# Attention stage: another split of the normalisation and the score limits between VectorE and ScalarE

## What was changed

The root and its reciprocal become Ln and then Exp with scale -0.5, both on ScalarE, with the copy of the sums between them. VectorE now normalises only the four target tiles and computes `shift` = -mean/root for the four source tiles; ScalarE normalises those with four Identity activations, placed at the end of its turn. TensorE's transposes wait for both halves, and the gather waits for ScalarE's half. The score factor goes into the copy of Q and E as its square root (both are scaled), and the two limits of the score become one instruction.

```diff
@@ -1525,6 +1526,30 @@
                                                 bass.IndirectOffsetOnAxis(ap=idx[at.slot][:, u:u + 1], axis=0)).then_inc(s_gat[at.slot], 16)
             pipeline(pool, GR, 0, step)
 
+        def apply_half(v, me, T, at, C, shift, s_t, s_m, s_ca, s_c, reciprocal):
+
+            free(v, s_ca, at, 2)
+            if reciprocal:
+                T.invert(v, me, half_count(at), EP, 2 * GT)
+            else:
+                v.wait_ge(T.root_ready, half_count(at))
+            me.done(v.scalar_tensor_tensor(shift[at.pair()][:, :], T.mean[:, 0:GT], -1.0, T.rstd[:, 0:GT], ALU.mult, ALU.mult))
+            me.settle()
+            v.sem_inc(s_m, 1)
+            free(v, s_t, at, 2)
+            over = lambda what: what[:, GT:2 * GT].rearrange("p (u a) -> p u a", a=1).to_broadcast([EP, GT, D])
+            me.done(v.tensor_tensor(C[:, GT:2 * GT, :], U[:, bass.ds(GT * at.n, GT), 0:D], over(T.mean), ALU.subtract))
+            me.settle()
+            v.tensor_tensor(C[:, GT:2 * GT, :], C[:, GT:2 * GT, :], over(T.rstd), ALU.mult).then_inc(s_c, 1)
+            ready(v, s_c, at)
+
+        def src_half(act, T, at, X, C, shift, s_t, s_m, s_ca):
+            ready(act, s_m, at)
+            free(act, s_t, at, 2)
+            for u in range(GT):
+                last = act.activation(C[:, u, :], X[:, u, :], ACT.Identity, bias=shift[at.pair()][:, u:u + 1], scale=T.rstd[:, u:u + 1])
+            last.then_inc(s_ca, 1)
+
         def stats_both(v, me, T, at, src_rows):
 
             one = lambda u: src_rows[:, u, :] if u < GT else U[:, bass.ds(GT * at.n + u - GT, 1), 0:D].rearrange("p a d -> p (a d)")
@@ -1949,6 +1974,8 @@
             ROW = [sb(f"l3_row{k}", [EP, GE], I32, c) for k in range(R)]
             idx = [sb(f"l3_idx{k}", [EP, GT], I32, c) for k in range(R)]
             norm = [Norm(f"l3{k}", c, EP, 2 * GT) for k in range(2)]
+            shift = [sb(f"l3_shift{k}", [EP, GT], c=c) for k in range(2)]
+            s_m2, s_ca, s_ln = sem("l3_scales_ready"), sem("l3_src_normed"), sem("l3_logs_ready")
             pT = pb("l3_pt", [D, 3, 512], c)
             pKQEV = pb("l3_pk", [EP, 4, 512], c)
             pU = pb("l3_pu", [EP, 512], c)
@@ -1973,7 +2000,7 @@
 
                 @block.gpsimd
                 def _(pool):
-                    gather_src(pool, X, out, idx, s_staged, s_c, s_gat)
+                    gather_src(pool, X, out, idx, s_staged, s_ca, s_gat)
 
                 @block.scalar
                 def _(act):
@@ -1986,19 +2013,28 @@
                             ready(act, s_at, o)
                             act.activation(HT[o.pair()][0:D, 2, :], pT[:, 2, 0:GE], ACT.Copy).then_inc(s_ah, 1)
                         if is_item(at, GR):
-                            norm[at.pair()].root(act, half_count(at), EP, 2 * GT)
+                            T = norm[at.pair()]
+                            act.wait_ge(T.var_ready, half_count(at))
+                            act.activation(T.w[:, 5, :], T.w[:, 4, :], ACT.Ln, bias=eps_col[0:EP, :], scale=1.0 / D).then_inc(s_ln, 1)
                         o = at.back(3)
                         if is_item(o, GR):
                             ready(act, s_u, o)
                             act.activation(U[:, bass.ds(GT * o.n, GT), :], by_tile(pU, WU), ACT.Copy).then_inc(s_uc, 1)
+                        if is_item(at, GR):
+                            T = norm[at.pair()]
+                            ready(act, s_ln, at)
+                            free(act, s_c, at, 2)
+                            act.activation(T.rstd[:, :], T.w[:, 5, :], ACT.Exp, scale=-0.5).then_inc(T.root_ready, 1)
                         o = at.back(2)
                         if is_item(o, GR):
                             ready(act, s_p, o)
                             free(act, s_sc, o, 1)
-                            act.activation(QE[:, :, :, :].rearrange("p a u d -> p a (u d)"), pKQEV[:, 1:3, 0:GT * D], ACT.Copy).then_inc(s_qe, 1)
+                            act.activation(QE[:, :, :, :].rearrange("p a u d -> p a (u d)"), pKQEV[:, 1:3, 0:GT * D], ACT.Copy, scale=math.sqrt(SCORE)).then_inc(s_qe, 1)
                             ready(act, s_sc, o)
                             free(act, s_u, o, 2)
                             act.activation(M[o.pair()][:, :, D:WU], SC[:, 0, :, :], ACT.Exp).then_inc(s_ex, 1)
+                        if is_item(at, GR):
+                            src_half(act, norm[at.pair()], at, X[at.slot], C[at.pair()], shift, s_t, s_m2, s_ca)
                     pipeline(act, GR, 3, step)
 
                 @block.tensor
@@ -2009,6 +2045,7 @@
                         o = at.back(1)
                         if is_item(o, GR):
                             ready(pe, s_c, o)
+                            ready(pe, s_ca, o)
                             free(pe, s_h, o, 1)
                             for h in range(2):
                                 for u in range(GT):
@@ -2076,7 +2113,7 @@
                             same_target(v, S[at.slot], ROW[at.slot], at.n).then_inc(s_same, 1)
                             landed(v, s_gat, at, 16 * GT)
                             stats_both(v, me, norm[at.pair()], at, X[at.slot])
-                            apply_both(v, me, norm[at.pair()], at, X[at.slot], C[at.pair()], s_t, s_c)
+                            apply_half(v, me, norm[at.pair()], at, C[at.pair()], shift, s_t, s_m2, s_ca, s_c, False)
                         o = at.back(2)
                         if is_item(o, GR):
 
@@ -2088,9 +2125,7 @@
                             me.done(v.tensor_reduce(SC[:, 1, :, :].rearrange("p u h -> p (u h)"), KQ[:, :, :].rearrange("p u (h d) -> p (u h) d", d=HD),
                                                     mybir.AxisListType.X, ALU.add))
                             me.settle()
-                            me.done(v.tensor_scalar(SC[:, 1, :, :], SC[:, 1, :, :], SCORE, 5.0, ALU.mult, ALU.min))
-                            me.settle()
-                            v.tensor_scalar(SC[:, 0, :, :], SC[:, 1, :, :], -5.0, None, ALU.max).then_inc(s_sc, 1)
+                            v.tensor_scalar(SC[:, 0, :, :], SC[:, 1, :, :], 5.0, -5.0, ALU.min, ALU.max).then_inc(s_sc, 1)
                     pipeline(v, GR, 3, step, me)
 
         carry_block(U, WU, "l3")
```

More of the change, by code:

```diff
@@ L1 @@
+import math
 from contextlib import ExitStack
```

## The program it belongs to

```python
h = jnp.maximum(_layernorm(x, axis=-1), 0.0)
Q_h = (h @ Wq + bq); K_h = (h @ Wk + bk); V_h = (h @ Wv + bv)      # (N, 8, 12)
E = edge_attr @ We + be
score = K_h[src] * Q_h[dst] / jnp.sqrt(12.0) * E
score = jnp.exp(jnp.clip(score.sum(-1, keepdims=True), -5.0, 5.0))
wV = segment_sum(V_h[src] * score, dst)
Z = segment_sum(score, dst)
x = x + wV / (Z + 1e-06)
```

## Baseline

| what | value |
|---|---|
| time, median of 3 (lowest to highest) | 3823.99 us (3817.24 to 3842.75) |
| profiled execution: its time, its span | 3844.71 us, 3843.0 us |
| busy in 3200 to 3300 us: PE, DVE, ACT, POOL | 82.86, 85.06, 65.91, 55.34 us of 100 |
| TensorE clock granted in that stretch | 0.85 of full speed |
| scores ready (`l_sc`, L2093), first and last of 50 | 3088.4 and 3513.7 us |

### One profiled run, no edit

One profiled execution on the slowest core, in us unless ns is written; L12 is line 12 of the kernel. 1 busy time (PEld: TensorE's weight loads), 2 busy tenths in 40 slices (PEclk: granted clock), 3 DMA queues, 4 the chain that ended last, 5 costly groups with the idle time before them and its releaser, 6 DMA issues. The chain is left out here.

```text
span 3843.0 us, 68774 instructions
## 1 busy us (share of the span) xinstructions
PE 2679.5 (70%) x16255; PEld 2067.9 (54%) x16255; DVE 2821.0 (73%) x10751; ACT 1552.5 (40%) x3221; POOL 2373.4 (62%) x1826
## 2 busy tenths in 40 slices
PE   6668888774999688888887677783444278886332
PEld 1256777663666565565654455553333277776221
DVE  8868888874788699999997799883444388885332
ACT  0012222221445588888886344441111066663000
POOL 3587777776888677774322555543556555552787
PEclk9877888876777799999998799995555588886555
DMA  9556666667333477777764677765777532221222
GB/s 320 163 104 129 132 130 132 123 118 67 78 77 71 143 226 219 222 223 211 208 202 142 183 221 225 214 180 162 205 208 207 151 81 73 74 74 36 61 62 46
DMA packets 575757, 566.81 MB, mean 147 GB/s; under 512 B 409420, under 2 KB 465158, under 8 KB 574851
## 3 DMA queue, kind: packets, MB, share of 16 engines
q1 hardware_dynamic: 359425, 393.50, 36.7%
q0 software_dynamic: 185600, 85.32, 13.1%
q10 hardware_dynamic: 30594, 86.60, 6.6%
HBM read 344.66 MB, written 259.93 MB: 157 GB/s over the span
## 5 line engine op out<-in xcount | busy, mean ns | idle before, releaser
L536 POOL DMA_INDIRECT x_table<-l_tot,l_to x200 | 403.8, 2019 | 127.1 <-DMA x_table<-l_tot,l_to 66.8
L1283 POOL DMA_INDIRECT edge_rows<-x_table,dst_i x200 | 242.7, 1214 | 282.3 <-SPq L1255 195.0
L1871 POOL DMA_INDIRECT out_dram<-edge_rows,end_i x200 | 239.1, 1196 | 246.1 <-issue 156.1
L1524 POOL DMA_INDIRECT l_x<-x_table,l_idx x200 | 254.0, 1270 | 218.6 <-issue 188.1
L639 PEld LDWEIGHTS l_plook<-deg_h,l_hot 128*125 128x125 f16 x3200 | 322.0, 154 | 96.9 <-issue 96.6
L639 PE MATMUL l_plook<-deg_h,l_hot 128*125 128x196 f16 x3200 | 331.0, 272 | 45.3 <-DVE l_sq L764 31.1
L1524 POOL DMA_INDIRECT l_x<-out_dram,l_idx x200 | 245.8, 1229 | 181.3 <-issue 173.5
L518 POOL DMA_INDIRECT l_x<-in_x_dram,dst_i x200 | 249.9, 1249 | 141.1 <-DMA l_x<-in_x_dram,dst_i 76.7
L967 POOL DMA_INDIRECT out_dram<-l3b_o,l3b_idx x200 | 241.9, 1210 | 117.6 <-issue 112.7
L1359 PE MATMUL n_pt<-ident,n_c 128*96 128x128 f32 x1566 | 208.9, 277 | 128.2 <-ACT n_c L1337 123.9
L1337 ACT ACTIVATE n_c<-n_x,n_shift,n_rstd 128x96 f32<-128x96 f32 (+1 forms) x783 | 290.1, 458 | 11.5 <-DVEq L1434 11.5
(11 more groups left out here) (280 smaller groups left out, 7526.1 us busy)
## 6 DMA issues: line engine op xcount, KB each, us to landing
n_x<-x_table SPq DMA_DIRECT2D x145, 384.0 KB, 3.2
x_table<-in_x_dram SPq DMA_DIRECT2D x16, 2343.8 KB
n_ag<-agg_table SPq DMA_DIRECT2D x97, 384.0 KB
x_table<-n_x SPq DMA_DIRECT2D x97, 384.0 KB
f_table<-n_f ACTq DMA_DIRECT2D x97, 384.0 KB, 3.8
agg_table<-zeros ACTq DMA_DIRECT2D x48, 768.0 KB, 4.7
l_row<-in_dst_dram SPq DMA_DIRECT2D x101, 244.1 KB
n2b_ft<-f_table SPq DMA_DIRECT2D x49, 384.0 KB
```

Source lines behind the costliest of these rows:

```text
L536: pool.indirect_dma_start(x1, bass.IndirectOffsetOnAxis(ap=to[g % R][:, u:u + 1], axis=0), TOT[g % R][:, u, :], None, compute_op=ALU.add). ...
L1283: pool.indirect_dma_start(U[:, t, 0:D], None, x2, bass.IndirectOffsetOnAxis(ap=dst_i[:, t:t + 1], axis=0)).then_inc(s_xd, 16)
L1524: pool.indirect_dma_start(X[at.slot][:, u, :], None, table, bass.IndirectOffsetOnAxis(ap=idx[at.slot][:, u:u + 1], axis=0)).then_inc(s_gat ...
L1871: pool.indirect_dma_start(out, bass.IndirectOffsetOnAxis(ap=end_i[:, t:t + 1], axis=0), U[:, t, 0:D], None, bounds_check=top, oob_is_err=F ...
```

## Measured

New time over old: 1.0919, so slower.

The changed kernel takes 4182.78 us (median of 4 runs, 4180.89 to 4194.81), the one before 3831.4 us (median of 4, 3817.24 to 3842.75): a ratio of 1.0919, with a 95% interval from 1.0881 to 1.0958. It is slower by 351 us, and lies above the range of the forecast.

A forecast was written before the change was run, and what follows sets the result against it. The prediction took a step-to-step loop through ScalarE, TensorE and VectorE to bound the attention stage: 12.9 us a turn, 4.3 more than before, taken as 4.5 for 49 turns, 220 us, giving 4045 us, range 3950 to 4120.

The forecast's parts named there:

- the loop closes: Attention stage: ScalarE's new order chains each step to the next through TensorE and VectorE; 12.9 us a turn, 4.3 more.
- The sum for one turn: Attention loop: activations, transposes, projections, sums, copy, table load, Exp, VectorE work and 0.3 for hand-overs, 12.9 us in all.
- TensorE's part: In the loop, from transposes to the copy of the sums: 1.06 + 0.53 + 2.67 + 1.04 + 0.13, forecast as 5.43 us.
- the clock adds "a little more": TensorE in the loop: longer waits bring slower transposes more often, so 4.5 us more per turn instead of 4.3.
- the loads stay: ScalarE: Exp after Ln needs a 1.28 us table load every step, at 0.7; with a shared table, 11.6 us and 3970.
- VectorE's saving buys nothing: Attention stage: 1.1 us per step leaves VectorE, but the loop paces; rival, VectorE stays the limit, 3770 us; faster 0.04.

## Afterwards

### Why the prediction was right about the direction and wrong about the size

The forecast was 4045 us, 3950 to 4120; the changed kernel took 4182.78 us, 351 more than the kernel before.

**The main cause.** The stage had been paced by VectorE, one step's vector work almost end to end, 8.68 us per turn. The change put the src normalisation last in ScalarE's in-order turn, behind the exponential of the scores, and the Exp of the root behind the copy of the sums. From then on each turn waits for itself: scores, exponential, src normalisation, transposes, projections, sums, copy, table load, Exp of the root, target half, next scores. At TensorE's full clock that loop takes 12.42 us, and because TensorE stands idle for about 6 us in it, it is granted about half of the clock in most of the stage, and the turn takes 15.71 us. Two runs show both parts. With the src normalisation moved ahead of the wait for the scores and the Exp of the root moved directly behind the Ln, the same instructions on every engine, the kernel took 3921.9 us instead of 4182.78. How the 96 us that it is still above the kernel before divide between the table loads and the clock was not tried. With the order left as changed and sixteen unused matrix products put into TensorE's idle time, the granted clock went from 0.53 to 1.00 and the kernel took 4014.09 us. So of the 7.03 us that a turn grew, 3.74 are the loop and 3.29 the clock.

**That the loop closes: right.** It was read from the diff and the order of instructions in each engine, and the trace after shows it line by line. The sum for one turn at full clock was 12.9 us; 12.42 was measured with the clock held up. TensorE's part, transposes to the copy of the sums, was forecast as 5.43 us (1.06 + 0.53 + 2.67 + 1.04 + 0.13) and took 5.07 there.

**That the clock adds "a little more": wrong, and this is the step that failed.** The forecast said that TensorE's slower transposes would return more often, and went from 4.3 us more per turn to 4.5. Measured is 7.03. The lengthening by the clock was 3.29 us, not 0.2. Every TensorE price in the sum came from one turn of the kernel before at the full clock, with eight transposes at 1.06 us; in the next turn of the same kernel they took 1.84, and in the changed kernel they take 1.87 to 1.90 in every turn. The same stretch of TensorE's work took 9.53 us in a turn with the lower clock, 5.07 at the full one, and a loop pays such a difference in full. The forecast's own numbers should have warned: they left TensorE with 5.3 us of work on the chain (1.06 + 0.53 + 2.67 + 1.04) in a turn of 12.9, and its product for the values, about 1 us, beside it. That is a wait of over 6 us in every turn, where the kernel before had waits of 1 to 2 us and a clock of 0.85. The profile of before also had its own examples, stages in which TensorE was busy for 2 to 4 tenths and the clock was 0.5. Priced at the lower clock, TensorE's part is 9.5 instead of 5.4 us, and the turn 17, close to the 17.02 us of a turn traced in the changed kernel at a granted clock of 0.50, which is 1.2 of 2.4 GHz; the mean of 15.71 is lower because in some turns, of about 14 us, the clock rises before the turn ends. The Trainium skill, "TensorE: Matmul & The Clock Gate", section "HAM oscillation — how this bites in real kernels", describes loops in which a wait in each round makes the following products start at the slow clock; the trace agrees, with eight transposes at 1.87 us behind an idle time of 5.89 us, and at 1.03 us behind one of 1.49 with the sixteen products. The idle time right ahead doesn't settle it alone: in the kernel before they took 1.84 us behind 1.53 us.

**That the loads stay: right.** There are 44 loads before Ln and 44 before Exp in 700 us, 1283 ns each. It was a guess, at 0.7: no row of the kernel before has an Ln. The Trainium skill, "ScalarE: Activation LUTs", section "Table sets: the hidden batching unit", says that one set holds both functions, so that Ln followed by Exp takes one load; in this kernel each of them has a load in every turn, and the measurement decides. Which set each load brings in, no run here shows. Their part in the loss is smaller than the loop's: with the Ln replaced by an Identity, so that no load is left in the loop, the kernel took 4084.62 us, 98 us less. Only the load in front of the Exp lies on the loop. The one in front of the Ln is followed by a wait of 4.5 us for the sums.

**That VectorE's saving buys nothing: right.** Its work per turn did fall, by about 1.1 us as forecast. But VectorE then waited 9.1 us per turn for the Exp of the root.

### What to carry to other kernels

When work is moved to an engine that runs in order, its place in that engine's turn matters more than its length: follow the waits once around all engines and see whether the new place lets a step wait for its own predecessor's end. Then read how long TensorE would stand idle in that loop, and price its part at the lower clock as well as at the higher one, because the two can differ by nearly a factor of two. An instruction that must wait should stand behind the ones that needn't: here moving the src normalisations ahead of the wait for the scores gave back 126 us, and moving the Exp of the root directly behind the Ln as well 261 in all.

### What was not expected of the hardware

More work made the kernel faster: sixteen unused matrix products per turn took 169 us off, by the clock alone. Half as many made no difference that could be told from none (16 us less, with overlapping intervals): they did not hold the clock up from turn to turn, and stretches of 0.50, 0.89 and 0.50 followed each other. And the busy share did not tell the clock: with the src normalisations one place earlier TensorE counted as busy for 78.72 us of 100 at a clock of 0.57, and in the kernel before for 82.86 us of 100 at 0.85.
